# Flamingo block with gated cross-attention and a ternary feed-forward: another order of work at both ends, and the key-value product on column quarters

### What is the reference?

```python
def attention(xn, ctx, mask):              # xn = layernorm(x)
    q, k, v = heads(xn @ Wq.T + bq), heads(ctx @ Wk.T + bk), heads(ctx @ Wv.T + bv)
    qp = relu(einsum('bhnd,fd->bhnf', q, Wqf))
    kp = relu(einsum('bhnd,fd->bhnf', k, Wkf)) * mask
    kv = einsum('bhnf,bhne->bhfe', kp, v)
    out = einsum('bhmf,bhfe->bhme', qp, kv) / (qp @ sum_n(kp) + 1e-8)
    return merge_heads(out) @ Wo.T + bo

def ffn(x):                                # x = layernorm(x1)
    h = x * rsqrt(mean(x * x) + 1e-5) * w_norm
    value, gate = split(act_quant(h) @ ternary(w_gv).T)
    u = value * silu(gate)
    return x + act_quant(u) @ ternary(w_out).T

x1 = x + tanh(g_xattn) * attention(layernorm(x), ctx, mask)
y = x1 + tanh(g_ffn) * ffn(layernorm(x1))
# act_quant: rows scaled by 127 / max|row| and rounded; ternary: weights rounded to -1, 0, 1 times a scale
```

### What was edited?

The key-value product runs on four column quarters of the array: each head's 64 features are cut into two parts of 32, and two heads fill the four quarters. Each head's values are followed by one column of ones (33 columns) in place of 32, and ScalarE's copy out of PSUM writes the values and spreads the one column of sums over 32, in two instructions where there was one. In the feed-forward stage the orders on all engines change: ScalarE takes a tile's input in first, VectorE does a tile's norms and rounding in one block and then the four products of the tile before (they stood between one another), and the last four down projections come after all gates. At the border and in the opening, loads and weight turns are put in another order (only the loads are shown; the same reordering of the turned weights stands on TensorE, VectorE and ScalarE).

```diff
+            def out_bank(t):
+
+                return bank[WO if t in (NTILE - 3, NTILE - 1) else OUT]
...
-            def v_and_ones(j, n, h, ones_first):
-
-                lo, apart = (0, HD + h * HD) if ones_first else (HD + h * HD, NH * HD - h * HD)
-                return bass.AP(vones, (j * VROW + lo), [[NT * VROW, n], [apart, 2], [1, HD]])
+            def value_columns(j, n):
+
+                return vones[0:n, j, :].rearrange("p (h e) -> p h e", e=HV)[:, :, 0:HD]
+
+            def one_columns():
+
+                return vones[:].rearrange("p j (h e) -> p j h e", e=HV)[:, :, :, HD]
...
                     load_key_weight(0)
-                    load_ctx(0, 0)
-                    for m in range(1, KC):
-                        load_key_weight(m)
-                    load_x(0)
-                    load_weight("v", wv_ld)
+                    for j, (t0, n) in enumerate(TT):
+                        sp.dma_start(ctx_nat[0:n, 0, j, :], ctx_dram[0, t0:t0 + n, :]).then_inc(first_ld[j], 16)
+                    load_key_weight(1)
+                    load_key_weight(2)
+                    for t0, n in ((0, 96), (96, SQ - 96)):
+                        sp.dma_start(x_nat[t0:t0 + n, :, :], x_dram[0:GB, t0:t0 + n, :].rearrange("r p d -> p r d")).then_inc(x_ld, 16)
+                    load_key_weight(3)
+                    sp.dma_start(bias_col[:, 1, :], a["L0_xattn_bk"].rearrange("(c p) -> p c", p=P),
+                                 allow_slow_non_contiguous=True).then_inc(small_ld, 16)
                     for i, n in enumerate(("L0_xattn_Wqf", "L0_xattn_Wkf")):
                         sp.dma_start(fmap_nat[:, i, :].rearrange("f (h d) -> f h d", h=HPC),
                                      a[n].rearrange("f (o d) -> f o d", o=1).to_broadcast((FD, HPC, HD))).then_inc(small_ld, 16)
                     sp.dma_start(mask_nat, a["mask_BxS2_ff1"]).then_inc(small_ld, 16)
-                    for i, n in enumerate(("L0_xattn_bq", "L0_xattn_bk")):
-                        sp.dma_start(bias_col[:, i, :], a[n].rearrange("(c p) -> p c", p=P),
-                                     allow_slow_non_contiguous=True).then_inc(small_ld, 16)
+                    load_weight("v", wv_ld)
...
+                    def turn_u(t):
+
+                        for w in range(2):
+                            sp.wait_ge(uq_ok, t * 2 + w + 1)
+                            if w == 0 and t >= 2:
+                                sp.wait_ge(out_mm, t - 1)
+                            sp.dma_start(uT[:, t % 2, 8 * w:8 * w + 8, :], uq[:, w * HID // 2:(w + 1) * HID // 2], transpose=True
+                                         ).then_inc(uT_ld[t % 2], 16)
+
+                    def store_tile(t):
+
+                        if t:
+                            sp.wait_ge(out_st, t * 16)
+                        sp.wait_ge(o_ok, t + 1)
+                        sp.dma_start(out_rows[t * P:(t + 1) * P, :], o_sb[:, t % 2, :]).then_inc(out_st, 16)
+
+                    for i in range(2, NTILE):
+                        if i == 4:
+                            store_attn(B - 1)
+                        if active(i, -2):
+                            load_tile(i + 2)
+                        turn_u(i - 2)
+                        turn_h(i)
+                        if 3 <= i < NTILE - 1:
+                            store_tile(i - 3)
+                    turn_u(NTILE - 2)
+                    store_tile(NTILE - 4)
+                    store_tile(NTILE - 3)
+                    turn_u(NTILE - 1)
+                    store_tile(NTILE - 2)
+                    store_tile(NTILE - 1)
...
-                        pool.tensor_copy(vones[:, :, 0:HD], mask_of(b, HD)).then_inc(ones_ok, 1)
-                        pool.tensor_copy(vones[:, :, HD + NH * HD:VROW], mask_of(b, HD)).then_inc(ones_ok, 1)
+                        pool.tensor_copy(one_columns(), mask_of(b, NH)).then_inc(ones_ok, 1)
...
-                        nc.scalar.activation(kv_sb[:].rearrange("f p e -> f (p e)"), kv_bank(b)[:], ACT.Copy).then_inc(kv_ok, 1)
+                        src = kv_bank(b)[:, 0:NP * HV].rearrange("f (i w e) -> f i w e", w=2, e=HV)
+                        pairs = [[NP * 2 * HD, P], [4 * HD, NP // 2]]
+                        nc.scalar.activation(bass.AP(kv_sb, 0, pairs + [[3 * HD, 2], [1, HD]]), src[:, :, :, 0:HD], ACT.Copy)
+                        nc.scalar.activation(bass.AP(kv_sb, HD, pairs + [[HD, 2], [1, HD]]),
+                                             src[:, :, :, HD:HV].to_broadcast((P, NP // 2, 2, HD)), ACT.Copy).then_inc(kv_ok, 1)
...
+                    for i in range(3, NTILE):
                         if active(i, -1):
                             take_in(i + 1)
-                        if active(i, 1):
-                            silu(i - 1, 2)
-                            silu(i - 1, 3)
-                        if active(i, 0):
-                            h_bf16(i)
+                        u_bf16(i - 2, 0)
+                        u_bf16(i - 2, 1)
+                        h_bf16(i)
+                        silu(i - 1, 0)
+                        base_row(i)
+                        for j in range(1, JB):
+                            silu(i - 1, j)
+                    for j in range(JB):
+                        silu(NTILE - 1, j)
+                    for t in range(NTILE - 2, NTILE):
+                        u_bf16(t, 0)
+                        u_bf16(t, 1)
...
-                                nc.vector.scalar_tensor_tensor(vones[0:n, j, HD:HD + NH * HD], m_bank(("v", r, j))[0:n, :],
-                                                               maskT[0:n, j, b:b + 1], bv_masked[0:n, j, :], ALU.mult, ALU.add
+                                nc.vector.scalar_tensor_tensor(value_columns(j, n), m_bank(("v", r, j))[0:n, :].rearrange("p (h e) -> p h e", e=HD),
+                                                               maskT[0:n, j, b:b + 1], bv_masked[0:n, j, :].rearrange("p (h e) -> p h e", e=HD),
+                                                               ALU.mult, ALU.add
                                                                ).then_inc(v_ok, 1)
...
+                    def out_row(t):
+
+                        dve.wait_ge(out_mm, t + 1)
+                        if t >= 2:
+                            dve.wait_ge(out_st, (t - 1) * 16)
+                        nc.vector.scalar_tensor_tensor(o_sb[:, t % 2, :], out_bank(t)[:], c2[:, t % UN:t % UN + 1],
+                                                       base[:, t % UN, :], ALU.mult, ALU.add).then_inc(o_ok, 1)
+
+                    for i in range(3, NTILE):
+                        residual_norm(i)
+                        weighted(i)
+                        scales(i)
+                        rounded(i)
+                        if i < NTILE - 1:
+                            out_row(i - 3)
+                        for j in range(JB):
+                            products(i - 1, j)
+                        u_scale(i - 1)
+                    for j in range(JB):
+                        products(NTILE - 1, j)
+                    u_scale(NTILE - 1)
+                    for t in range(NTILE - 4, NTILE):
+                        out_row(t)
...
                         for p in range(NP):
                             for j, (t0, n) in enumerate(TT):
-                                for q in range(2):
+                                for quarter in range(4):
+                                    q, part = divmod(quarter, 2)
                                     h = 2 * p + q
                                     c, k = divmod(h, HPC)
-                                    last = nc.tensor.matmul(
-                                        kv_bank(b)[q * FD:(q + 1) * FD, p * 2 * HD:(p + 1) * 2 * HD].rearrange("f (a e) -> f a e", a=2),
-                                        kmap[0:n, kmap_tile(b, j), (k * KC + c) * FD:(k * KC + c + 1) * FD],
-                                        v_and_ones(j, n, h, ones_first=p % 2), start=(j == 0), stop=(j == NT - 1))
+                                    f0 = (k * KC + c) * FD + part * HD
+                                    last = nc.tensor.matmul(kv_bank(b)[quarter * HD:(quarter + 1) * HD, p * HV:(p + 1) * HV],
+                                                            kmap[0:n, kmap_tile(b, j), f0:f0 + HD], vones[0:n, j, h * HV:(h + 1) * HV],
+                                                            start=(j == 0), stop=(j == NT - 1))
...
+                    def down(t):
+
+                        pe.wait_ge(uT_ld[t % 2], turned(t, 2))
+                        if t == 0:
+                            pe.wait_ge(wout_ld, 16)
+                            pe.wait_ge(kv_ok, B)
+                        elif t == NTILE - 3:
+                            pe.wait_ge(ln, (NTILE - 1) * LN_STEPS + 1)
+                        else:
+                            pe.wait_ge(o_ok, t if t < NTILE - 3 else t - 1)
+                        for k in range(HC):
```

(139 more changed lines are left out.)

52 lines of the change are left out of this document (9 added, 43 removed).

### What does the profiler show before the change?

One profiled execution on the slowest core, in us unless ns is written; L12 is line 12 of the kernel. 1 busy time (PEld: TensorE's weight loads), 2 busy tenths in 40 slices (PEclk: granted clock), 3 DMA queues, 4 the chain that ended last, 5 costly groups with the idle time before them and its releaser, 6 DMA issues.

```text
span 1308.4 us, 29144 instructions
## 1 busy us (share of the span) xinstructions
PE 1246.7 (95%) x12579; PEld 976.6 (75%) x12579; DVE 754.9 (58%) x1326; ACT 541.1 (41%) x926; POOL 256.0 (20%) x239
## 2 busy tenths in 40 slices
PE   6999999999999999999999999999879999999996
PEld 6898989988989988898989899888434444444442
DVE  5255526535644653663565275356757777777774
ACT  4454444534343444234343434343424434443442
POOL 1011101101100100110111021012223443344331
PEclk9999999999999999999999999999989999999998
DMA  6335322332331223333223232524334443444333
GB/s 179 96 106 172 118 78 80 92 87 71 109 94 57 69 71 79 87 99 88 62 71 93 66 101 69 151 64 132 100 87 97 107 107 89 102 106 103 89 81 77
DMA packets 182432, 123.85 MB, mean 95 GB/s; under 512 B 123232, under 2 KB 148352, under 8 KB 182176
## 3 DMA queue, kind: packets, MB, share of 16 engines
q1 hardware_dynamic: 182304, 121.98, 34.4%
HBM read 79.87 MB, written 19.40 MB: 76 GB/s over the span
## 4 chain that ended last, share of the span: by engine, by line
PE 78%; DVE 8%; issue 7%; POOL 4%; DMA 1%; ACT 1%; SPq 0%; POOLq 0%; DVEq 0%; ACTq 0%
PE m_banks L1194 16%; PE m_banks L1195 15%; PE m_banks L1196 15%; PE bank L1291 7%; PE m_banks L1334 7%; PE bank L1486 3%; PE bank L1267 3%; PE m_banks L1448 3%; DVE um L1021 2%; PE m_banks L1421 2%; PE bank L1307 2%; DVE u L1017 2%; POOL uround L642 2%; POOL aT_lo L595 1%; PE bank L1194 1%
## 5 line engine op out<-in xcount | busy, mean ns | idle before, releaser
L1194 PE MATMUL m_banks<-ctxT_hi,wkT_hi 128*128 128x362 f32 x512 | 171.8, 336 | 3.2 <-DVE wkT_lo L876 2.7
L768 ACT ACTIVATE kT_qT<-m_banks,bias_col 128x361 f32<-128x361 f32 x128 | 72.0, 564 | 243.2 <-PE m_banks L1196 238.4
L1101 DVE SCALAR_TENSOR_TENSOR vones<-m_banks,maskT,bv_masked 128x512 f32<-128x512 f32 (+1 forms) x96 | 72.1, 751 | 168.1 <-PE m_banks L1196 168.1
L1195 PE MATMUL m_banks<-ctxT_lo,wkT_hi 128*128 128x362 f32 x512 | 168.2, 328 | 0.0
L1196 PE MATMUL m_banks<-ctxT_hi,wkT_lo 128*128 128x362 f32 x512 | 167.9, 328 | 0.0
L896 DVE TENSOR_TENSOR ctxT_lo<-bank,ctxT_hi 128x512 fp32r<-128x512 f32 (+1 forms) x95 | 62.7, 660 | 173.1 <-ACT ctxT_hi L668 172.9
L1194 PE MATMUL m_banks<-wvT_hi,ctxT_hi 128*128 128x512 f32 (+1 forms) x384 | 157.6, 410 | 0.0
L577 POOL TENSOR_TENSOR bv_masked<-bv_bc,maskT 128x1536 f32<-128x1536 f32 x32 | 89.8, 2808 | 326.4 <-DVE vones L1101 321.5
L1196 PE MATMUL m_banks<-wvT_hi,ctxT_lo 128*128 128x512 f32 (+1 forms) x384 | 151.2, 394 | 0.0
L1195 PE MATMUL m_banks<-wvT_lo,ctxT_hi 128*128 128x512 f32 (+1 forms) x384 | 151.2, 394 | 0.0
L1448 PE MATMUL m_banks<-wgvT,hT 128*128 128x512 bf16 x560 | 129.4, 382 | 4.5 <-DVE u L1017 3.2
(11 more groups left out here) (144 smaller groups left out, 2151.8 us busy)
## 6 DMA issues: line engine op xcount, KB each, us to landing
ctx_nat<-in_ctx SPq DMA_DIRECT2D x32, 512.0 KB, 5.0
w_stage<-in_L_ffn_w_gv SPq DMA_DIRECT2D x32, 512.0 KB, 4.1
w_stage<-in_L_ffn_w_out SPq DMA_DIRECT2D x16, 512.0 KB, 4.3
ctx_nat<-in_ctx SPq DMA_DIRECT2D x32, 210.0 KB, 5.4
x_nat<-in_x SPq DMA_DIRECT2D x8, 800.0 KB
attn_scratch<-attn_sb SPq DMA_DIRECT2D x32, 200.0 KB, 3.8
attn_in<-attn_scratch SPq DMA_DIRECT2D x25, 256.0 KB, 3.0
x_in<-in_x SPq DMA_DIRECT2D x25, 256.0 KB, 3.4
```

Source lines behind the costliest of these rows:

```text
L768: nc.scalar.activation(kT[:, c, :], m_bank(("kt", r, c))[:, 0:SK], ACT.Identity, bias=bias_col[:, 1, c:c + 1]).then_inc(kt_ok, 1)
L1101: nc.vector.scalar_tensor_tensor(vones[0:n, j, HD:HD + NH * HD], m_bank(("v", r, j))[0:n, :], maskT[0:n, j, b:b + 1], bv_masked[0:n, j, :] ...
L1194: nc.tensor.matmul(out_, lh, rh, start=(k == 0), stop=False)
L1195: nc.tensor.matmul(out_, lh, rl, start=False, stop=False)
```

### What were the times without the change?

| | |
|---|---|
| profiled execution | 1310.08 us, span 1308.4 us |
| TensorE busy (matmul) | 1246.7 us, 95% of the span |
| VectorE, ScalarE, GpSimd busy | 754.9, 541.1, 256.0 us |
| key-value product, TensorE busy | 96.6 us in 3072 records |
| mapped keys, TensorE busy | 95.4 us in 3072 records |
| output projection, first of three products: idle before it | 24.2 us, for the low part that GpSimd makes |
| down projection: idle before it | 18.5 us, for the transposed activations |
| 1000 to 1250 us (feed-forward) | TensorE busy 229.8, VectorE 194.3, ScalarE 108.7, GpSimd 98.7 us |
| granted TensorE clock, mean | 0.992 of full speed |

### Did it help?

The kernel now needs 4.4% more time.

The changed kernel takes 1374.59 us, the median of 4 runs (1366.98 to 1387.83), against 1313.13 us before: a ratio of 1.0443 (95% interval 1.0365 to 1.0522), slower. The ratio leaves out the run of 1387.83 us, which fell in the slower state; the median of the other three is 1368.46 us. The profiled execution took 1368.46 us with a span of 1366.7 us.

A forecast was written before the change was run, and what follows sets the result against it. The prediction took TensorE to bound both stages the change touches. 1312.9 - 31 (key-value product) - 22 (feed-forward tiles) - 7 (end) - 2 (opening) gave about 1250 us, range 1232 to 1285.

The forecast's parts named there:

- the -31 us of the key-value product: Attention stage: 192 records on four independent quarters save 1.3 us a batch, counted as 1.0 us over 31 batches.
- The rival: Key-value product: 27 to 31 ns is a cost per record, 2.7 us more a batch, about 1365 us; slower: 0.11.
- Feed-forward: Feed-forward tiles: TensorE's 1.15 us wait goes, VectorE bounds next near 13.4 to 13.6 us; -22 us over 22 tiles.
- The end: Kernel end: down projections and gates fill the 5.51 us wait, last product no longer runs 5.40 us; -7 us.
- The opening: Start of the kernel, loads and weight turns in another order: perhaps -2 us.

### Why was the prediction wrong?

The forecast was 1250 us, from 1312.9 - 31 (key-value product) - 22 (feed-forward tiles) - 7 (end) - 2 (opening), with a range of 1232 to 1285. The kernel took 1374.59 us.

- **Main cause: the quarters ask for instructions faster than they arrive.** The key-value product of a batch became 192 records (a record is a weight load and a matmul), 384 instructions, in place of 96 records, 192 instructions. TensorE runs 128 records in 1.29 us, while blocks of 256 instructions came 3.4 to 3.5 us apart, so it stops in or just behind the burst, at multiples of 126 to 128 records, for 0.2 to 3.7 us. In the attention stage it idled 73.4 us with no engine or data to wait for, which the profile calls "issue", against 1.3 us before. With the halves alone put back (all the rest of the change kept) the idle time was 3.8 us and the kernel took 1288.3 us, against 1368.46 us in the traced execution with the quarters: the quarters cost 80 us, more than the whole loss.

- **It is the supply, not the quarters in the array.** The same 192 records idled 73.4 us where the change puts them, 22.6 us as one burst behind the second key product, 37.7 us with a third of them moved behind the first value product, and 0.39 us in four parts between the key products; and one such burst ran through in 1.76 us. These three kernels were still slow (1495.94, 1369.74 and 1422.7 us). In the first and the last the moved product waited 68 us for VectorE to clear its PSUM bank, and the mapped keys waited 50.2 and 32.1 us for copies that the product had covered; the second kept half of the stalls and waited 25 us for such copies. All three lost time at a low clock (122.9, 42.7 and 41.0 us). That the fetch of blocks is the limit is read from the transfers: 16.4 KB each, and every one of the 51 stalls of the stage that last over 0.1 us ended 2.2 to 2.8 us after one had begun. The fetch itself could not be changed, and why it comes no faster is open.

- **The step that failed: the -31 us of the key-value product, "a batch takes about 1.65 us: 1.3 us less".** It priced the product by the array alone. That price was nearly right: 9 ns a record, about 1.76 us for a burst that ran through, and 30.4 us less busy time in all. The supply of instructions was put at nothing, and the stretch around the product already asked for much: mapped keys, product and attention product were 224 records, 448 instructions, in 6.64 us before, 67 in each us. After, they would be 640 instructions in about 5.45 us, 117 in each us, and 256 in 3.4 us are 75. By these figures the kernel before lay just under the supply, where its profile shows one stall of 1.3 us.

- **A second cost, not in the sum: the clock.** Around the stalls of 14 of the 31 batches the granted clock fell to its lower level for several us; behind others as long (2.14 us up to 609.82) it did not. The windows after around a stall of 2.13 us that ends at 515.86 (start and end, length, busy time, clock):

```profile
512.00:516.00 4.00, 1.87 (x164) 1.00 0.01 4
516.00:520.00 4.00, 4.00 (x128) 0.55 0.01 4
520.00:524.00 4.00, 4.00 (x12) 0.60 0.01 4
```

  Part of each of the last two windows ran at the lower level, 1.2 GHz, and lost 1.8 and 1.6 us. Over the stage this is 30.7 us, as much as the quarters saved in the array (30.4 us).

- **The rival had the time and not the reason.** The prediction's rival, a fixed cost of 27 to 31 ns for every record, would have given about 1365 us, close to the measured time, and that is luck. Records start 9 ns apart; the average of the small matmuls before was no price of a record.

- **Feed-forward: the right mechanism, less than half the size.** Predicted were 22 us, 1.0 us for each of 22 tiles; the period fell from 14.56 to 14.13 us, and 0.43 us over 22 tiles are 9.5 us. VectorE was named as the next bound at 13.4 to 13.6 us, from its busy time before, but its rounding of the norm, 0.55 us before, took 1.57 us, because GpSimd's addition of the output bias now ran in the same moment. With the halves back and that addition held until the rounding was done, the rounding took 0.49 us, the period was 13.13 us, and the kernel took 1269.74 us, 18.6 us less than without that edit. The Trainium skill, "SBUF — State Buffer", section "SBUF: two separate sides", names a port pair that VectorE in its two-port modes and GpSimd hold in turn, the other blocked for the whole instruction. The trace agrees in the one direction that it shows: the rounding grew by about the length of an addition, 1.26 us, while the addition kept its length. It does not show a full block each time: in the kernel before, a rounding that began 0.27 us before the recorded end of such an addition (1132.09 and 1132.36 us) still took only 0.55 us. That the addition made the rounding long is shown by moving it; that the port is the reason is not.

- **The end: the step failed, and its 7 us came from elsewhere by luck.** All that follows the first gate product of the feed-forward gained 17.7 us (390.3 to 372.6). From that product to the sixth output projection it took 73.5 us in place of 82.0, 8.5 us less, a gain at the border that the sum had no term for. The 18 periods from there to the last output projection gained another 8.5 us (262.8 to 254.3). From the last output projection to the end, where 7 us were forecast, the same work took 44.8 us in place of 45.5. The wait of 5.51 us before the last product was filled, but four waits of 3.17, 2.02, 1.12 and 2.01 us took its place, 8.3 us against 9.0 in all at the end before, and the last product still took 5.31 us, not 3.63.

- **The opening.** The first key-value product began at 66.5 us against 66.3 (67.2 and 65.2 us in two traces with the halves put back): none of the 2 us can be seen.

### What carries over to other kernels?

A burst of small matmuls has a price in instructions beside its price in the array: count instructions for each microsecond over the densest stretch, and compare with the fastest stretch that the trace shows without "issue" idle time, before cutting a product into more and smaller matmuls. When TensorE idles on "issue" in places that shift from batch to batch, count the records between two stalls, and look for a transfer on the instruction queue ahead of each. And when two engines' orders are changed, look at which instructions of VectorE and GpSimd come to run in the same moment.

### What did the runs show of the hardware?

- Matmul records on four column quarters, 33 columns each, started 9 ns apart. The Trainium skill, "TensorEngine Tiling (Array Packing)", section "Instruction Overhead", has about 60 cycles for each matmul; 9 ns at 2.4 GHz are 22 cycles, so across the four quarters together the trace differs and decides; spread over them, each quarter got a record every 35 ns on average, 83 cycles, so for one quarter no run here shows it wrong.
- Instructions came in packets of 16.4 KB, one for about 126 pairs of weight load and matmul, and no closer than 3.3 us in any of the traces. In the changed kernel's attention stage each stall over 0.1 us ended 2.2 to 2.8 us after one had begun.
- With 73.4 us of stalls the attention stage also lost 30.7 us to the lower clock, in 14 stretches of several us; before, with 1.3 us of idle time, it lost nothing. Not every stall of about 2 us was followed by such a stretch.
- VectorE's rounding of 128 by 512 float32 took 0.49 us alone and 1.57 us when an addition of 1.26 us on GpSimd started within 0.02 us of it.
